# Reordering the second layer: gating between the scans, down product ahead of phase, linear products one pass later

**Profiler page.** How to read it: one execution, slowest core, us unless ns; L and a number is a source line. 1 busy time by engine, 2 the same in 40 slices (tenths; PEclk the granted TensorE clock), 3 DMA queues, 4 the chain that set the end, 5 groups by cost and what they waited for, 6 DMA issues and landing times.

```text
span 1842.0 us, 26732 instructions
## 1 busy us (share of the span) xinstructions
PE 1803.3 (98%) x9518; PEld 1405.9 (76%) x9518; DVE 1337.7 (73%) x1841; ACT 1168.5 (63%) x2414; POOL 768.0 (42%) x692
## 2 busy tenths in 40 slices
PE   6999999999999999999999999999999999999997
PEld 5788887777777777787777777777777777777653
DVE  6476447697869776977697768777877787778654
ACT  3353447677667766867586768676867676666442
POOL 4611233455235624553364346434643363323222
PEclk9999999999999999999999999999999999999998
DMA  4244542344244423442343244333533443233001
GB/s 140 69 123 123 147 134 92 126 132 143 69 132 132 143 75 121 154 121 86 115 155 115 87 126 150 108 102 116 166 95 101 126 156 97 92 115 114 29 1 46
DMA packets 172645, 206.02 MB, mean 112 GB/s; under 512 B 11617, under 2 KB 116449, under 8 KB 172386
## 3 DMA queue, kind: packets, MB, share of 16 engines
q1 hardware_dynamic: 172514, 204.32, 35.3%
HBM read 200.35 MB, written 3.93 MB: 111 GB/s over the span
## 4 chain that ended last, share of the span: by engine, by line
PE 94%; DVE 3%; issue 1%; ACT 1%; DMA 0%; SPq 0%; POOL 0%; DVEq 0%; POOLq 0%; ACTq 0%
PE PS L1363 25%; PE PS L1373 18%; PE PS L1419 18%; PE PS L1406 10%; PE PS L1334 8%; PE PS L1345 4%; PE PS L1384 3%; PE PS L1508 2%; PE PS L1394 1%; DVE acc L1032 1%; PE PS L1430 1%; PE PS L1525 1%; DMA xb_raw<-up_wT_in 0%; PE PS L1536 0%; PE PS L1530 0%
## 5 line engine op out<-in xcount | busy, mean ns | idle before, releaser
L1032 DVE SCALAR_TENSOR_TENSOR acc<-PS,par_all,acc 128x510 f32<-128x510 f32 (+2 forms) x480 | 356.0, 742 | 193.8 <-ACT acc L665 189.5
L685 ACT ACTIVATE E<-csb,bias_t 128x256 f32<-128x256 f32 (+1 forms) x1024 | 381.2, 449 | 83.8 <-PE PS L1406 82.1
L352 POOL TENSOR_TENSOR wo_lo<-wo_raw,wo_hi 128x512 fp32r<-128x512 f32 x128 | 165.2, 1291 | 482.8 <-ACT wo_hi L709 482.8
L1047 DVE TENSOR_TENSOR E<-E,cbm 128x768 f32<-128x768 f32 x256 | 293.7, 1158 | 0.0
L1363 PE MATMUL PS<-xn_hi,wx_hi 128*128 128x512 f32 x640 | 266.3, 416 | 3.5 <-DVE acc L1032 3.5
L1363 PE MATMUL PS<-xn_lo,wx_hi 128*128 128x512 f32 x640 | 251.4, 393 | 0.0
L1363 PE MATMUL PS<-xn_hi,wx_lo 128*128 128x512 f32 x640 | 250.5, 391 | 0.0
L370 POOL TENSOR_TENSOR sqsum<-sqsum,sq 128x512 f32<-128x512 f32 x112 | 150.8, 1346 | 184.3 <-ACT sq L704 184.3
L1373 PE MATMUL PS<-xn_hi,wg_hi 128*128 128x512 f32 x512 | 210.1, 410 | 0.0
L1419 PE MATMUL PS<-wo_hi,yn_hi 128*128 128x512 f32 x512 | 202.6, 396 | 0.8 <-DVE yn_lo L1066 0.8
L1373 PE MATMUL PS<-xn_hi,wg_lo 128*128 128x512 f32 x512 | 200.3, 391 | 0.0
(11 more groups left out here) (179 smaller groups left out, 3345.8 us busy)
## 6 DMA issues: line engine op xcount, KB each, us to landing
csb<-cs_rows SPq DMA_DIRECT2D x128, 768.0 KB, 5.1
wo_raw<-out_wT_in SPq DMA_DIRECT2D x128, 256.0 KB, 2.7
wx_raw<-in_wT_in SPq DMA_DIRECT2D x80, 256.0 KB, 2.9
wg_raw<-in_wT_in SPq DMA_DIRECT2D x64, 256.0 KB, 2.9
xb_raw<-gate_wT_in SPq DMA_DIRECT2D x28, 256.0 KB, 3.0
xb_raw<-up_wT_in SPq DMA_DIRECT2D x28, 256.0 KB, 3.3
dw_raw<-down_wT_in SPq DMA_DIRECT2D x28, 256.0 KB, 2.7
out<-total SPq DMA_DIRECT2D x8, 256.0 KB, 2.1
```

The source lines that it names most:

```text
L352: nc.gpsimd.tensor_tensor(lo, value, hi.bitcast(F32), ALU.subtract).then_inc(done, 1)
L685: a = nc.scalar.activation(E[:, c % 2, b, h, ROWS[s]], csb[:, c % 2, h, b, ROWS[s]], ACT.Exp, bias=bias_t[:, 4 * (d % 2) + 2 * b + s, GH * ...
L1032: nc.vector.scalar_tensor_tensor(out=dst, in0=by_batch(PS[:, BX, :])[:, :, 0:SEQ - k], scalar=tap_par(d, t, 3 - k), in1=dst, op0=ALU.mult, ...
L1047: nc.vector.tensor_tensor(E[:, c % 2, b], E[:, c % 2, b], m, ALU.mult).then_inc(S["sc_done"], 1)
```

**Old kernel.**

- median of 3 runs: 1843.5 us (1841.2 to 1844.33)
- the profiled execution: its own time: 1843.79 us
- its span: 1842.0 us
- PE (TensorE matmul) busy over the span: 1803.3 us (98%)
- DVE (VectorE) busy: 1337.7 us (73%)
- ACT (ScalarE) busy: 1168.5 us (63%)
- POOL (GpSimd) busy: 768.0 us (42%)
- PE busy in 1700 to 1720 / 1720 to 1740 us: 17.77 / 18.82 of 20 us
- PE busy in 1760 to 1780 us (loop): 18.14 of 20 us
- PE busy in 1820 to 1843 us (tail): 13.32 of 23 us
- granted PE clock in 1822 to 1826 / 1828 to 1834 / 1834 to 1842 us: 1.00 / 0.50 / 0.71

**Reference program.**

```python
xn = _layernorm(x)
h = einsum(xn, Win) + bin                      # 512 -> 64
for l in range(4):
    y = silu(layernorm(h))
    h = h + sconv(y) * sc_lin                  # a decaying complex recurrence along the sequence
    y = silu(layernorm(h) @ W1.T + b1)         # 64 -> 256
    h = h + y @ W2.T + b2                      # 256 -> 64
attn = layernorm(h) @ Wout.T + bout            # 64 -> 512
x = x + attn + xn @ (W * mask).T               # the linear, 512 -> 512
```

**Modification.** In the entry, the centring of weight columns, two normalised tiles and a statistics step of VectorE change places in the last channel tiles; the small bias products of TensorE are split, those for the entry bias ahead of the last output product and those for the FFN bias behind `carry(0, 0)`; the first linear tile and the output-bias product leave the entry. ScalarE scales the phase matrices before the FFN weights. In the loop, the linear of a pass is that of tile t-1 instead of t, in one stretch of three quarters ahead of `down_l1`, which now precedes `phase`; VectorE puts `hidden` between the two scans and behind them. The output-bias product stands in the first pass. In the tail, chain 1's variance, spread and normalising come first, its `hidden` ahead of the output additions, the last linear tile fills in, and the output products use other PSUM banks.

The core of the diff:

```diff
-OUT_BANKS = [7, 1, 7, 1, 2, 3, 4, 5]
+OUT_BANKS = [2, 3, 4, 5, 7, 0, 2, 3]
@@ ScalarE @@
-            act.wait_ge(S["b1_mm"], 1)
-            for l in range(DEPTH):
-                nc.scalar.activation(w1_all[:, l, :], ...)        # scaling of the FFN weights
 ...
+            act.wait_ge(S["b1_mm"], 2)
+            for l in range(DEPTH):
+                nc.scalar.activation(w1_all[:, l, :], ...)
             for t in range(1, 2 * DEPTH):
 ...
                 hidden_act(1 - first, (t - 1 + first) // 2)
+                if t == 1:
+                    act.wait_ge(S["bt_mm"], 1)
+                    nc.scalar.activation(bias_o[:], PS[:, LIN, :], ACT.Copy).then_inc(S["bt_ready"], 1)
+                    nc.scalar.activation(wout[:], wout[:], ACT.Copy, scale=blp[:, 1:2]).then_inc(S["bt_ready"], 1)
+            square_l1(1, 2 * DEPTH - 1)
             square_l1(0, 2 * DEPTH)
-            square_l1(1, 2 * DEPTH - 1)
@@ VectorE @@
                     elif last and q == 8:
                         mask_linear(2)
+                        center_columns()
                     elif last and q == 9:
-                        for j in range(4):
-                            normalize2(j)
+                        normalize2(0)
+                        normalize2(1)
 ...
             for t in range(1, 2 * DEPTH):
                 p, m = t % 2, 1 - t % 2
                 var_eps(p, t - p)
                 var_eps(m, t - m)
-                add_linear(t - 1)
+                if t >= 2:
+                    add_linear(t - 2)
                 normed(p, t - p)
                 normed(m, t - m)
                 phase_z(p, (t - p) // 2)
-                phase_scans(p, (t - p) // 2)
+                phase_scan(p, (t - p) // 2, 0)
                 hidden(m, (t - m) // 2, 0)
+                phase_scan(p, (t - p) // 2, 1)
                 hidden(m, (t - m) // 2, 1)
+                phase_rows(p, (t - p) // 2)
+            var_eps(1, 2 * DEPTH - 1)
             var_eps(0, 2 * DEPTH)
-            var_eps(1, 2 * DEPTH - 1)
-            add_linear(TT - 1)
+            add_linear(TT - 2)
+            normed(1, 2 * DEPTH - 1)
             normed(0, 2 * DEPTH)
-            normed(1, 2 * DEPTH - 1)
-            add_output(0, 2)
             hidden(1, DEPTH - 1, 0)
             hidden(1, DEPTH - 1, 1)
+            add_output(0, 2)
+            var_eps(1, 2 * DEPTH)
+            add_linear(TT - 1)
             add_output(2, 4)
-            var_eps(1, 2 * DEPTH)
             normed(1, 2 * DEPTH)
             add_output(4, TT)
@@ TensorE, entry @@
             out_product(e, CT - 2)
-            out_product(e, CT - 1, range(2))
-            square_sums(e, last=True)
-            out_product(e, CT - 1, range(2, 4))
-            pe.wait_ge(S["ms_ready"], PAIRS)
-            pe.wait_ge(S["w_loaded"], 80)
             pe.wait_ge(S["cmat_ready"], 1)
-            for l in range(DEPTH):
-                for f in range(2):
-                    a = mm(...w1_all...)          # FFN bias, 8 products
-            a.then_inc(S["b1_mm"], 1)
             mm(PS[:, VAR, 16:17], cmat[:], blp[:, 0:1], ...)      # entry bias
 ...
+            out_product(e, CT - 1, range(2))
+            pe.wait_ge(S["b1_added"], 1)
+            square_sums(e, last=True)
+            out_product(e, CT - 1, range(2, 4))
             pe.wait_ge(S["cen_step"], 3)
 ...                                               # enter(0, ...), variance(0, 0)
-            linear(0, (0,))
             spread(0, 0)
             xn2_transposes(4)
-            linear(0, (1,))
             xn2_transposes(5)
+            carry(0, 0)
+            for l in range(DEPTH):
+                for f in range(2):
+                    a = mm(...w1_all...)
+            a.then_inc(S["b1_mm"], 1)
 ...                                               # enter(1, 0, blk)
-            mm(PS[:, UP[0], :], blp[0:64, 2:3].to_broadcast([64, 128]), wout[0:64, :], ...)
-            mm(PS[:, UP[0], :], ones_row[:], bout_row, ...).then_inc(S["bt_mm"], 1)
-            carry(0, 0)
             xn2_transposes(6)
-            linear(0, (2,))
             xn2_transposes(7)
 ...                                               # enter(1, 1, blk), phase(0, 0)
@@ TensorE, loop and tail @@
                 variance(m, t - m)
-                linear(t - 1, (KT - 1,))
+                if t >= 2:
+                    linear(t - 2, (KT - 1,))
                 spread(p, t - p)
                 spread(m, t - m)
                 up(m, (t - m) // 2)
                 carry(m, t - m)
                 carry(p, t - p)
-                pe.wait_ge(S["lin_added"], t)
-                linear(t, (0, 1))
+                if t == 1:
+                    mm(PS[:, LIN, :], blp[0:64, 2:3].to_broadcast([64, 128]), wout[0:64, :], ...)
+                    mm(PS[:, LIN, :], ones_row[:], bout_row, ...).then_inc(S["bt_mm"], 1)
+                    pe.wait_ge(S["bt_ready"], 1)
+                else:
+                    pe.wait_ge(S["lin_added"], t - 1)
+                linear(t - 1, range(KT - 1))
+                down_l1(m, (t - m) // 2)
                 phase(p, (t - p) // 2)
-                down_l1(m, (t - m) // 2)
-                linear(t, (2,))
+            variance(1, 2 * DEPTH - 1)
             variance(0, 2 * DEPTH)
-            variance(1, 2 * DEPTH - 1)
-            linear(TT - 1, (KT - 1,))
+            linear(TT - 2, (KT - 1,))
+            spread(1, 2 * DEPTH - 1)
             spread(0, 2 * DEPTH)
-            spread(1, 2 * DEPTH - 1)
             up(1, DEPTH - 1)
             carry(1, 2 * DEPTH - 1)
+            pe.wait_ge(S["lin_added"], TT - 1)
+            linear(TT - 1, range(KT - 1))
             pe.wait_ge(S["bt_ready"], 2)
-            pe.wait_ge(S["lin_added"], TT)
+            down_l1(1, DEPTH - 1)
             pe.wait_ge(C[0]["n_done"], 2 * DEPTH + 1)
-            output(0, 2)
-            down_l1(1, DEPTH - 1)
-            output(2, 4)
+            output(0, 4)
             variance(1, 2 * DEPTH)
+            linear(TT - 1, (KT - 1,))
             spread(1, 2 * DEPTH)
```

More of the change, by code:

```diff
@@ L512, in double @@
                         power(d - 1)
-                    if last and q == 8:
+                    if last and q == 7:
                         pool.wait_ge(S["var2_ready"], 1)
@@ L548, in _, with add_bias @@
             power_rows(6, 8, 3)
[L549 to L557, removed]
+            def add_bias(j):
+                if j == 0:
+                    pool.wait_ge(S["bt_ready"], 1)
+                pool.wait_ge(S["lin_added"], j + 1)
+                nc.gpsimd.tensor_tensor(total[:, j, :], total[:, j, :], bias_o[:], ALU.add).then_inc(S["bias_added"], 1)
+            for t in range(1, 2 * DEPTH):
+                p, m = t % 2, 1 - t % 2
+                power(p, t - p)
+                power(m, t - m)
+                if t >= 2:
+                    add_bias(t - 2)
+            power(1, 2 * DEPTH - 1)
+            power(0, 2 * DEPTH)
+            add_bias(TT - 2)
             power(1, 2 * DEPTH)
+            add_bias(TT - 1)
         @block.scalar
@@ L817, in _ @@
             nc.scalar.activation(geo[:, 8, :], geo[:, 8, :], ACT.Tanh).then_inc(S["r_ready"], 1)
-            act.wait_ge(S["b1_mm"], 1)
-            for l in range(DEPTH):
-                nc.scalar.activation(w1_all[:, l, :], w1_all[:, l, :], ACT.Copy, scale=lpar_all[:, l, 7:8]).then_inc(S["scaled"], 1)
             act.wait_ge(S["b1_added"], 1)
@@ L829, in _ @@
             copy_xn2T(7)
-            act.wait_ge(S["bt_mm"], 1)
-            nc.scalar.activation(bias_o[:], PS[:, UP[0], :], ACT.Copy).then_inc(S["bt_ready"], 1)
-            nc.scalar.activation(wout[:], wout[:], ACT.Copy, scale=blp[:, 1:2]).then_inc(S["bt_ready"], 1)
+            act.wait_ge(S["b1_mm"], 2)
+            for l in range(DEPTH):
+                nc.scalar.activation(w1_all[:, l, :], w1_all[:, l, :], ACT.Copy, scale=lpar_all[:, l, 7:8]).then_inc(S["scaled"], 1)
             for t in range(1, 2 * DEPTH):
@@ L837, in _ @@
                 half_silu(first, (t - first) // 2)
+                if t == 1:
+                    act.wait_ge(S["b1_ready"], 1)
                 hidden_act(1 - first, (t - 1 + first) // 2)
+                if t == 1:
[3 more added lines that the diff above has]
+            square_l1(1, 2 * DEPTH - 1)
             square_l1(0, 2 * DEPTH)
-            square_l1(1, 2 * DEPTH - 1)
             hidden_act(1, DEPTH - 1)
@@ L1164, in double @@
                         tile_statistics(2 * q - 9)
+                        if q == 6:
+                            statistics(0, 4)
                     elif last and q == 7:
-                        statistics(0, 4)
                         dve.wait_ge(S["lin_loaded"], 32)
@@ L1203, in phase_z, with phase_scan, phase_rows @@
                 nc.vector.tensor_tensor(hx[:, x], z, trig[:, :, l, :], ALU.mult).then_inc(C[x]["phase_step"], 1)
[L1205 to L1208, removed]
+            def phase_scan(x, l, r):
+                if r == 0:
```

(86 more changed lines are left out.)

**Estimate beforehand.** The prediction took TensorE as nearly always busy in the last 125 us, so moved work counts only as idle time filled or opened. Its terms, -4.7 + 2.9 - 1.6 = -3.4 us, gave 1840.1 us, range 1836.5 to 1843.5.

**After the run.** About level: a run takes 0.28% more time than it did.

The kernel after takes 1848.56 us against 1843.22 us before (20 executions of each, ratio 1.0028, 95% interval 1.002 to 1.0036): slower by 5.3 us, and outside the predicted range of 1836.5 to 1843.5 us. Its profiled execution took 1849.27 us, with a span of 1847.5 us.

The account below looks back on a forecast made before the run.

Parts of the forecast that it names:

- The entry loses 4.7 us of products, so the loop starts 4.7 us earlier: Entry: output-bias pair (2.1 us) and three quarters of linear tile 0 (2.6 us) leave, so the first pass starts 4.7 us earlier.
- The first pass costs 2.9 us more: First pass: the output-bias pair returns, 2.1 us, and linear tile 0 waits about 0.8 us for ScalarE's bias copy.
- No change in passes 2 to 7: Loop: the same products stand between carry and the next variance, and phase starts later too; 0 us per pass.
- The tail gains 1.6 us: Tail: hidden gating no longer behind two output additions, and the last eight output matmuls (3.79 us) partly at full clock; 1.6 us gained.
- The exposed square: Loop: phase, now last in a pass, exposes the square before the second variance by 0.5 us in each of six passes.
- The strongest way to the other side: Loop and entry: the exposed square, plus 2 us from a clock drop to 0.5 between entering and spread; about 1845 us; slower 0.11.
- the sum of -3.4 us: Whole kernel: entry -4.7, first pass +2.9, passes 2 to 7 0, tail -1.6 us, giving 1840.1 us.

**Why the prediction was wrong: the work was counted at the full clock.**

The main cause: with the change, TensorE's granted clock falls to half in the entry and again in the first pass, and most products there take twice as long. In the profiled execution after the change the clock is at 0.50 of 2.4 GHz, its lower level of 1.2 GHz, from about 1724 to 1737.6 us and from about 1744.4 to 1758 us. With products that nobody reads put into TensorE's two gaps, and the new order otherwise kept, the kernel took 1842.4 us instead of 1848.56 us (0.9997 of the time before, instead of 1.0028). With VectorE's old order as well it took 1838.75 us, against 1848.11 us with that order and no such products: between these two the clock is the difference, 9.4 us. The 20 executions of the changed kernel say the same without an edit: eighteen have a mean clock of 0.990 to 0.994 and take 1845.84 to 1852.3 us, the two at 0.998 take 1838.57 and 1840.6 us, where the forecast lay.

What TensorE did before each fall: in the entry it did the tiny variance product (2 columns), then waited 2.43 us for GpSimd's power of the inverse root; the quarter of a linear tile that had stood there was moved into the loop. Behind the wait came 128-column transposes, 16 gate-bias matmuls of one column each and the 128-column entry products; they ran at the low clock until 1737.6 us, shown as busy for 4.00 of 4 us from 1728 us on. In the first pass it again had the variance products, the waits for power (0.51 and 0.32 us) and no linear quarter between them. These waits alone did not bring the second fall: with only the entry's wait filled, the profiled execution kept a granted clock of 1.00 through a first pass with the same waits. The Trainium skill, "TensorE: Matmul & The Clock Gate", section "What's actually happening", says that the clock has two states, 1.2 and 2.4 GHz, that throttled is the default and that activity releases it; the trace agrees on the two levels (the `up` product, 8 matmuls of 256 columns, takes 1.13 us in one pass and 2.08 us in another). So it is shown that the clock makes the loss and that products in the entry's wait mend it. That the quarter taken out of this wait is what starts the fall is not shown: moved out of the gap of the old kernel, it made 1844.1 us, which can't be told from no change (ratio 0.9996 to 1.0015).

Step by step:

- *The entry loses 4.7 us of products, so the loop starts 4.7 us earlier.* This step failed most: in the changed kernel the loop starts 3.5 us later. It counted moved work at the full clock, and took every product that leaves as time saved. But the first of the three linear quarters had stood inside TensorE's wait for GpSimd's power; its going saved nothing and left the wait bare. The timeline before (L1508 is the quarter, L1525 the spread, L1501 chain 0's entry products; start us, us, engine, line, operation, [idle before <- releaser]):

```profile
1721.72 4.16 PE L1501 MATMUL PS<-xn2T,cen 128*64 128x128 f32 x32
...
1727.03 1.10 PE L1508 MATMUL PS<-lin_w,xn2T 128*128 128x512 f32 x2
1728.60 0.66 PE L1525 MATMUL PS<-ident,lstat 128*64 128x128 f32 x8 [0.46 <-POOL lstat L544]
```

  The same products after:

```profile
1718.93 2.57 PE L1523 MATMUL PS<-xn2T,cen 128*64 128x128 f32 x32
...
1725.22 1.12 PE L1547 MATMUL PS<-ident,lstat 128*64 128x128 f32 x8 [2.43 <-POOL lstat L544]
```

  From the spread to the first pass the changed kernel takes 15.74 us (1725.22 to 1740.96), against 10.18 us with the clock held and VectorE's old order (1725.12 to 1735.30): 5.6 us are the clock's. In that run the loop started 4.3 us earlier than before (74.74 against 79.06 us from the first statistics). That this is near 4.7 is partly luck: the two other quarters and the output-bias pair are 3.8 us, the wait behind the variance is 1.0 us longer (2.43 against 1.43 us), and the old kernel had lost 1.6 us in a fall of its own (32 entry products in 4.16 us instead of 2.57).
- *VectorE's reordering costs nothing.* The forecast had no term for it. From the first statistics to the first output addition the new order takes 61.39 us instead of 58.14; with the old order put back it was 58.25 us. The trace shows two parts. The first weight mask takes 2.31 us instead of 1.21, where it now runs beside a GpSimd product, and the centring (2.1 us, from 1691.46 to 1693.60 us) stands where VectorE was on the chain of waits. The timeline after the change (start us, us, engine, line, operation):

```profile
1678.44 1.27 POOL L352 TENSOR_TENSOR wo_lo<-wo_raw,wo_hi 128x512 fp32r<-128x512 f32 x1 [1.04 <-ACT wo_hi L716]
1678.49 2.31 DVE L1081 TENSOR_TENSOR lin_w<-lin_w,lin_mask 128x1024 f32<-128x1024 f32 x1
```

  The timeline before it:

```profile
1680.62 1.27 POOL L352 TENSOR_TENSOR wo_lo<-wo_raw,wo_hi 128x512 fp32r<-128x512 f32 x1 [0.97 <-ACT wo_hi L709]
1681.06 0.85 DVE L859 TENSOR_SCALAR norm_s<-mean_var 128x4 f32<-128x4 f32 x1
1681.82 1.21 DVE L1071 TENSOR_TENSOR lin_w<-lin_w,lin_mask 128x1024 f32<-128x1024 f32 x1
```

  Before, a four-column statistics step ran beside GpSimd's product and the mask came when that was nearly over. The centring stood at 1708.54 us before, and VectorE was on the chain there too; in the changed kernel the chain runs over TensorE from 1703.45 us on, so what VectorE no longer had to do there shortened nothing. What the order is worth is known only roughly: with both gaps filled the old order took 0.24% less, some 4 us (ratios 0.9997 and 0.9973), of which the profiled executions show 2.1 us by the start of the first pass and 1.7 us as a clock fall in the first pass. With the clock low it took 0.08% less (1.0020 against 1.0028), within the noise.
- *The first pass costs 2.9 us more, by the output-bias pair and the wait for ScalarE's copy.* Right at the full clock: 13.89 us with the clock held, against 11.07 us before, so 2.8 us, with 0.67 us of wait (1743.60 to 1744.27). In the changed kernel it took 19.85 us, 6.0 us more, at the low clock.
- *No change in passes 2 to 7.* Nearly, pass by pass: 10.85 us against 11.07, which makes 1.4 us over the six, since six linear matmuls in one row take 2.58 us where four and two apart took 1.72 and 1.05. The exposed square that the forecast feared as a way to the other side did not come: the second variance starts 0.68 us after the first in both orders (1760.81 and 1761.49 us after the change).
- *The tail gains 1.6 us.* It gained 2.4 us. One of the two reasons given shows in the rows: the last eight output matmuls run at the full clock, 1.99 us instead of 3.79. What the other, the gating moved ahead of the output additions, is worth was not measured by itself.
- *The strongest way to the other side* did name a clock fall in the longer gap between entering and spread, but at 2 us, for which it gives no row, and in the entry only. In the profiled execution the falls lasted over 13 us each and cost 5.6 and 6.0 us.

So the sum of -3.4 us came out where the clock held, but by luck and not by its terms. With unread products in the entry's wait alone (the spread still came 3.0 us after the start of the variance, so they cost nothing there), the profiled execution had the clock at 1.00 up to the tail. Against the kernel before, its entry was 2.2 us shorter (forecast 4.7), its first pass 2.8 us longer (2.9), passes 2 to 7 1.4 us shorter (0) and the tail 2.5 us shorter (1.6), 3.2 us in all: loop and tail gave the 2.3 us that the entry missed, VectorE's order being part of that miss. In the median execution the clock turned this into +5.3 us.

**What to carry to other kernels.**

Ahead of moving a filler product out of a wait of TensorE, read the granted clock around that wait: a product that covers nothing on the chain of waits may still be what holds the clock, and a fall costs the work of the following microseconds once more (5.6 and 6.0 us here). The profile of the changed kernel shows TensorE as 98% busy, and for some 27 us of it the clock was at half, so compare the time of one instruction of known shape in both traces before looking for waits. Where a change loosens several places at once, test the clock with unread products in the gaps first, and read the granted clock of that run too: here a third gap stayed open, and its fall hid in what looked like the cost of an order.

**What the runs showed of the hardware.**

- A fall lasted over 13 us while TensorE was shown as busy (4.00 of 4 us in 1728 to 1736 us), through one-column matmuls, 128-column transposes and even 512-column products (the output-bias pair and the linear ran at 0.50 from 1749 to 1758 us, with 0.69 us of wait between them). Other falls were short: the kernel before came back from its fall in the entry within 4 us, and so did the changed kernel with VectorE's old order in the execution that was profiled.
- The same kernel falls in some executions and not in others: mean clocks of 0.990 to 0.998 in the 20 executions of the changed kernel, and times from 1838.57 to 1852.3 us, against 1840.86 to 1845.35 us for the kernel before.
- A product of two SBUF tiles on VectorE took 2.31 us instead of 1.21 when it started beside a GpSimd product of 1.27 us, so it was longer by nearly the whole of that product. The second such product stands beside a GpSimd product in both kernels and takes 2.32 and 2.33 us. The Trainium skill, "SBUF — State Buffer", section "Who interferes with whom", says that such a VectorE product contends with GpSimd's reads and that the order of issue decides which of the two blocks; the rows agree, with GpSimd's product starting 0.05 us ahead and VectorE's taking longer.
